# Overlapping the stages of a four-layer kernel, and moving the tokens and the maxima's transposition in its attention

**Profiler page.** One profiled execution on the slowest core, in us unless ns is written; L12 is line 12 of the kernel. 1 busy time (PEld: TensorE's weight loads), 2 busy tenths in 40 slices (PEclk: granted clock), 3 DMA queues, 4 the chain that ended last, 5 costly groups with the idle time before them and its releaser, 6 DMA issues.

```text
span 1621.3 us, 53478 instructions
## 1 busy us (share of the span) xinstructions
PE 1433.2 (88%) x22818; PEld 776.2 (48%) x22818; DVE 1250.0 (77%) x2555; ACT 1051.3 (65%) x1466; POOL 390.7 (24%) x266
## 2 busy tenths in 40 slices
PE   0699589999696589999999999999999999999996
PEld 0466345555596125544445544544445444454442
DVE  5688577888577488887888888888878888888862
ACT  0344266666363117787777777777777777787786
POOL 0500011110300402044152241440431513404111
PEclk9999799999797569999999999999999999999998
DMA  9000266665000441633724535436347255363432
GB/s 221 1 1 0 35 104 106 107 106 91 1 0 1 100 101 7 111 66 61 123 36 92 111 21 118 90 39 122 55 71 122 26 103 100 31 120 68 61 22 27
DMA packets 58858, 112.56 MB, mean 69 GB/s; under 512 B 20456, under 2 KB 44904, under 8 KB 58520
## 3 DMA queue, kind: packets, MB, share of 16 engines
q1 hardware_dynamic: 58296, 108.20, 40.2%
q0 software_dynamic: 352, 1.30, 0.3%
HBM read 54.29 MB, written 26.10 MB: 50 GB/s over the span
## 4 chain that ended last, share of the span: by engine, by line
PE 52%; DVE 15%; DMA 11%; ACT 7%; SPq 6%; issue 4%; POOL 4%; DVEq 0%; ACTq 0%; POOLq 0%
PE ps L1021 22%; PE ps L1098 10%; DVE arena L1445 8%; PE ps L933 5%; PE ps L908 4%; DMA arena<-arena 4%; PE ps L948 4%; DMA k_dram<-arena 2%; ACT arena L843 2%; ACT arena L722 2%; PE ps L995 2%; DMA q_dram<-arena 2%; DMA x<-x_in 2%; SPq L407 2%; SPq L438 2%
## 5 line engine op out<-in xcount | busy, mean ns | idle before, releaser
L1445 DVE TENSOR_REDUCE arena<-ps 128x1 f32<-128x392 f32 x1600 | 802.2, 555 | 161.8 <-PE ps L1021 161.5
L843 ACT ACTIVATE arena<-ps 112x784 f32<-112x784 f32 x896 | 699.1, 822 | 181.7 <-PE ps L1021 176.9
L1021 PE MATMUL ps<-arena 112*32 112x392 bf16 (+2 forms) x13312 | 705.2, 334 | 43.6 <-ACT arena L843 17.4
L1021 PEld LDWEIGHTS ps<-arena 112*32 112x32 bf16 (+2 forms) x13312 | 342.9, 95 | 463.6 <-DVE arena L1445 133.7
L1098 PE MATMUL ps<-arena 112*32 112x392 f32 x3584 | 375.9, 492 | 0.3 <-ACT arena L843 0.3
L622 POOL TENSOR_TENSOR arena<-arena 128x784 f32<-128x784 f32 x31 | 58.0, 1872 | 562.9 <-DMA arena<-arena 562.9
L933 PE MATMUL ps<-arena 96*128 96x392 f16 x768 | 142.2, 336 | 21.5 <-DMA arena<-arena 16.0
L722 ACT ACTIVATE arena<-ps,magic,arena 128x784 f32<-128x784 f32 x128 | 128.1, 1004 | 36.9 <-PE ps L933 36.6
L1098 PEld LDWEIGHTS ps<-arena 112*32 112x32 f32 x3584 | 110.8, 110 | 40.0 <-ACT arena L843 1.0
L933 PEld LDWEIGHTS ps<-arena 96*128 96x128 f16 x768 | 67.4, 98 | 94.9 <-ACT arena L722 29.7
L908 PE MATMUL ps<-arena 64*64 64x392 f32 x1152 | 102.2, 501 | 1.5 <-ACT arena L688 1.5
(11 more groups left out here) (132 smaller groups left out, 1178.9 us busy)
## 6 DMA issues: line engine op xcount, KB each, us to landing
arena<-arena SPq DMA_DIRECT2D x256, 84.2 KB, 2.7
arena<-q_dram SPq DMA_DIRECT2D x64, 294.0 KB, 4.9
arena<-k_dram SPq DMA_DIRECT2D x62, 294.0 KB, 4.6
q_dram<-arena SPq DMA_DIRECT2D x48, 196.0 KB, 6.8
k_dram<-arena SPq DMA_DIRECT2D x45, 196.0 KB, 4.0
x<-x_in SPq DMA_DIRECT2D x8, 784.0 KB, 21.1
out<-x SPq DMA_DIRECT2D x16, 392.0 KB, 5.2
arena<-arena SPq DMA_DIRECT2D x124, 49.0 KB, 6.2
```

The lines of the kernel that those rows point to most:

```text
L843: nc.scalar.activation(probs[w % 2][:, 2 * pair:2 * pair + 2, :], two(2 * place, rows=slice(0, TT)), ACT.Exp).then_inc(s_taken, 1)
L1021: last = nc.tensor.matmul(to[at:end, :], stationary[:, at:end], moving, start=start, stop=stop, tile_position=(0, at))
L1445: nc.vector.tensor_reduce(mx[img % 2][:, c, v:v + 1], scores, AX.X, ALU.max).then_inc(s_mf, 1)
```

**Starting point.**

| What | Value |
|---|---|
| Time, median of 3 runs | 1622.87 us (1622.33 to 1623.06) |
| The profiled execution: its time, and its span | 1624.22 us, 1621.3 us |
| TensorE matmul busy | 1433.2 us (88%) |
| VectorE busy | 1250.0 us (77%) |
| ScalarE busy | 1051.3 us (65%) |
| GpSimd busy | 390.7 us (24%) |
| Instructions | 53478 |

**Task.**

```python
def reference(x, ...):
    x = x + L0(gn(x))    # 3x3 convolution, weights mixed per image from 4 experts
    x = x + L1(gn(x))    # 3x3 convolution in 4 groups, 2-bit weights, partial sums quantised
    x = x + L2(gn(x))    # two DCTs, along the columns and along the rows
    x = x + L3(gn(x))    # attention with 4 heads over 784 tokens

def gn(v):               # 32 groups of 2 channels, per image
    return (v - mean(v)) / sqrt(var(v) + 1e-5)

def L0(x):
    h = relu(mean(x, (2, 3)) @ fc1_w.T)
    prob = softmax((h @ fc2_w.T + fc2_b).reshape(B, 4, 64) / sqrt(16), axis=1)
    return conv(x, einsum('bko,koihw->boihw', prob, weight))

def L1(x):               # per group g of 16 input channels
    w_p, w_n = lsq(relu(w), s_w, 0, 3), lsq(relu(-w), s_w, 0, 3)
    return sum_g lsq(conv(x_g, w_p), s_p, -128, 127) - sum_g lsq(conv(x_g, w_n), s_n, -128, 127)
    # lsq(v, s, a, b) = round(clip(v / s, a, b)) * s

def L2(x):
    return einsum('bchv,kh->bckv', einsum('bchw,vw->bchv', x, D), D)

def L3(x):
    xs = tokens(gn(x) * gn_w + gn_b)
    q, k, v = split(xs @ w_proj.T + b_proj)
    attn = softmax(einsum('bihk,bjhk->bijh', q, k) * sqrt(16), axis=2)
    h = einsum('bjhk,bijh->bihk', v, attn) @ w_out.T + b_out
    return h * sigmoid(h) + xs
```

**Modification.** The hardware loops of the first three stages are written out. Statistics are joined in groups of pairs (`STATS`) on VectorE by a shuffle of neighbouring partitions, with no matmul, and the groups are placed inside the stages. x's first quarter is loaded ahead of most parameters. The first steps of a stage are placed in the one before: normalisation and the first shifted copies in the last pairs of the first stage, the first DCT step ahead of the last sums, and attention's products of the first two pairs in the third stage (`PRODUCTS`), with their splits by GpSimd. In the second stage a convolution's 128 output rows are two matmuls of 64, the sums have two f16 parts instead of three bf16 parts, and are placed between convolutions. In attention GpSimd makes the later tokens, the maxima are joined by one reduction, transposed into a bank of the maxima's ring, and negated and split from PSUM by VectorE; ScalarE's copy of them goes. The diff, cut:

```diff
...
+        STATS = {"0a": (0, 4), "0b": (4, 8), "0c": (8, 16), "1a": (0, 12), "1b": (12, 16), "2a": (0, 12), "2b": (12, 16),
+                 "3a": (0, 4), "4a": (0, 4), "3b": (4, 12), "4b": (4, 12), "3c": (12, 16), "4c": (12, 16)}
...
+        FC1_PAIR, FC2_PAIR = {1: 1, 5: 2}, {2: 1, 6: 2}
+        PRODUCTS = {10: "q", 11: "k", 12: "v", 14: "q", 15: "k"}
...
+            sp.dma_start(par[:, 0:PARAMS_L1], params[:, 0:PARAMS_L1]).then_inc(s_par_l1, 16)
...
+                sp.wait_ge(s_pool, 5 + 4 * of)
                 store_parts(sp, s_stored[of], of)
+                sp.wait_ge(s_stored[of], 48)
+                stack_step(0, -3, of)
+                stack_step(1, -2, of)
             for of in range(2):
-                sp.wait_ge(s_stored[of], 96 - 48 * of)
-                stack_step(0, -1, None, of)
-
-            def spread(s, i):
-
...
+            def tokens(p):
+                pool.wait_ge(s_affine, 2 if p < 12 else 3)
+                nc.gpsimd.tensor_scalar(xs[:, :], xp(p), col(scale3, p), col(shift3, p), ALU.mult, ALU.add
+                                        ).then_inc(s_xs, 1)
...
+                if s + 1 < B and has_qk(s + 1):
+                    pool.wait_ge(s_s, at_ring(s, "v") + 1)
+                    pool.wait_ge(s_pool, n_pool(s))
+                    tokens((s + 4) // 2)
...
-            def take_mt(n, place, img):
-                act.wait_ge(s_s, n + 1)
-                if not isinstance(img, int) or img > 0:
-                    act.wait_ge(s_negm, img)
-                nc.scalar.activation(neg32[:, :], ps[0:NM, 2 * place, 0:128], ACT.Copy,
-                                     scale=-1.0).then_inc(s_taken, 1)
...
+            def l1_conv(p, u):
+                im, g = divmod(u, NG)
+                if g == 0:
+                    pe.wait_ge(s_shift[im], 32 * NG * (p + 1))
+                if 8 * p + u >= 2:
+                    pe.wait_ge(s_round, 8 * p + u - 1)
+                elif u == 1:
+                    pe.wait_ge(s_added, 3 * (NP - 1))
+                for c in range(2):
+                    for y in range(3):
+                        top = (y + c * HC) * WP
+                        rhs = shifted[im][:, g, top:top + HC * WP].rearrange("p (y x) -> p y x", x=WP)[:, :, 0:W]
+                        for at in (0, C):
+                            last = nc.tensor.matmul(ps[at:at + C, 2 * (u % 2) + c, 0:CH], w1[:, g, y, at:at + C],
+                                                    rhs, start=(y == 0), stop=(y == 2), tile_position=(0, at))
+                last.then_inc(s_psum1, 1)
+            def l1_sum(p, first, end):
                 bank = 4 + 2 * (p % 2)
-                pe.wait_ge(s_quant, lin(lambda q: 8 * (q + 1), p, i, 2))
-                if p >= 2:
-                    pe.wait_ge(s_sumx, lin(lambda q: q - 1, p, i, 2))
-                for c in range(2):
-                    for n in range(3 * NG):
-                        g, k = n // 3, n % 3
-                        for im in range(2):
-                            last = nc.tensor.matmul(
-                                ps[im * C:(im + 1) * C, bank + c, 0:CH], sdiag[:, k, g, :],
-                                quant[2 * (p % 2) + im][:, g, c * CH:(c + 1) * CH],
-                                start=(n == 0), stop=(n == 3 * NG - 1))
-                last.then_inc(s_sum, 1)
-
-            def l1(p, i):
-                l1_conv(p, i)
-                if p >= 1:
-                    l1_sum(p - 1, i)
-
-            pair_steps(l1, pe)
-            l1_sum(NP - 1, None)
-
-
-
-            group_stats(2)
-
-            def step2(k, q, p, i):
-
-                def at(n, m=1):
-                    return lin(lambda r: m * (r + q - p) + n, p, i, 2)
+                if first == 0:
+                    pe.wait_ge(s_quant, 8 * (p + 1))
+                    if p >= 2:
+                        pe.wait_ge(s_sumx, p - 1)
+                    elif p == 0:
+                        pe.wait_ge(s_added, 3 * NP)
+                for k in range(first, end):
+                    c, n = divmod(k, 2 * NG)
+                    g, half = divmod(n, 2)
+                    for im in range(2):
+                        last = nc.tensor.matmul(
+                            ps[im * C:(im + 1) * C, bank + c, 0:CH], sdiag[:, half, g, :],
+                            quant[2 * (p % 2) + im][:, g, c * CH:(c + 1) * CH],
+                            start=(n == 0), stop=(n == 2 * NG - 1), tile_position=(0, im * C))
+                if end == SUM_STEPS:
+                    last.then_inc(s_sum, 1)
+            SUM_STEPS = 4 * NG
+            SUM_AT = {3: (0, 3), 4: (3, 6), 5: (6, 9), 6: (9, 12), 7: (12, SUM_STEPS)}
+            def l1(p):
+                for u in range(2 * NG):
+                    l1_conv(p, u)
+                    if p >= 1 and u in SUM_AT:
+                        l1_sum(p - 1, *SUM_AT[u])
+            for p in range(NP):
+                l1(p)
...
+                    if k == 3 and p in PRODUCTS:
+                        product(p)
                     if 0 <= p - k < NP:
-                        step2(k, p - k, p, i)
...
+            def free_bank(n):
+                if n >= MAX_BANKS:
+                    pe.wait_ge(s_mf, n + 1 - MAX_BANKS)
+                return BANK_MAX + n % MAX_BANKS
...
+            def max_t(img):
+                bank = free_bank(nth_t(img))
+                pe.wait_ge(s_mx, img + 1)
+                nc.tensor.transpose(ps[0:NM, bank, 0:128], mx_all[:, :], P("ident")).then_inc(s_m, 1)
...
+            for p in range(NP + 3):
+                l2(p)
+                if p == 0:
+                    l1_sum(NP - 1, 0, SUM_STEPS)
+            pe.wait_ge(s_stack[0], stacked(1))
+            pe.wait_ge(s_e2[2], 2 * NP)
+            max_chunk(0, 0)
+            pe.wait_ge(s_v2, 2 * NP)
+            max_chunk(0, 1)
+            for m in range(1, NM + AHEAD):
+                if m == NM:
+                    pe.wait_ge(s_stack[1], stacked(1))
+                if m == units_before_t(0):
+                    max_t(0)
+                max_unit(m)
+            pe.wait_ge(s_e2[1], 2 * NP)
...
+                    if u == U_MT and s + 1 < B:
+                        max_t(s + 1)
...
+            def group_front(name, source, gm):
+                span = STATS[name]
+                n = slice(*span)
+                link(v.stream_shuffle(flat(swapped, span), flat(source, span), [k ^ 1 for k in range(32)]))
+                v.tensor_tensor(flat(both, span), flat(source, span), flat(swapped, span), ALU.add)
+                link(v.tensor_tensor(dev[:, n], source[:, n, 0], swapped[:, n, 0], ALU.subtract))
+                v.tensor_scalar(gm[:, n], both[:, n, 0], 0.5, None, ALU.mult)
+                link(v.scalar_tensor_tensor(tmp[:, n], dev[:, n], 0.25, dev[:, n], ALU.mult, ALU.mult))
+                link(v.scalar_tensor_tensor(tot[:, n], both[:, n, 1], 0.5, tmp[:, n], ALU.mult, ALU.add))
+                v.tensor_scalar(tot[:, n], tot[:, n], EPS, None, ALU.add).then_inc(s_var, 1)
...
+            for p in range(4):
+                early_stats(p)
+            group_front("0a", mv, gmean)
...
+            def l0(p):
+                if p == 0:
+                    group_back("0b", grstd)
+                    pool_inputs(1)
                 if p + 2 < NP:
-                    mix(p + 2, i)
-                dve.wait_ge(s_conv, lin(lambda q: q + 1, p, i, 2))
+                    mix(p + 2)
+                if 1 <= p <= 4:
+                    early_stats(6 + 2 * p)
+                    early_stats(7 + 2 * p)
+                if p == 4:
+                    group_front("0c", mv, gmean)
+                    group_back("0c", grstd)
+                    pool_inputs(2)
+                if p == 12:
+                    group_front("1a", mv, gmean)
+                if p == 13:
+                    group_back("1a", grstd)
+                    norm1(0)
+                if p == 14:
+                    norm1(1)
+                dve.wait_ge(s_conv, p + 1)
...
-            def join_max(img, m):
-                wait_apart(dve, s_mf, 2 * m)
-                v.tensor_tensor(mx_all[:, :], mx[img % 2][:, 0, :], mx[img % 2][:, 1, :], ALU.max).then_inc(s_mx, 1)
-            def split_max(n):
-                dve.wait_ge(s_taken, n)
-                link(v.tensor_copy(negm[:, 0, :], neg32[:, :]))
-                v.tensor_tensor(negm[:, 1, :], neg32[:, :], negm[:, 0, :], ALU.subtract).then_inc(s_negm, 1)
...
+            def join_max(img):
+                dve.wait_ge(s_mf, nth_chunk(NM * (img + 1) - 1, 1) + 1)
+                if img >= 1:
+                    dve.wait_ge(s_m, nth_t(img - 1) + 1)
+                v.tensor_reduce(mx_all[:, :], mx[img % 2].rearrange("p c n -> p n c"), AX.X, ALU.max).then_inc(s_mx, 1)
+            def split_max(img):
+                n = nth_t(img)
+                dve.wait_ge(s_m, n + 1)
+                if img >= 1:
+                    dve.wait_ge(s_neg_stored, 16 * img)
```

(190 more changed lines are left out.)

836 lines of the change are left out of this document (382 added, 454 removed).

**Effect.** Change in run time: -3.6%.

The changed kernel takes 1565.33 us (median, 1556.03 to 1569.44), against 1622.6 us: a ratio of 0.9639, with a 95% interval of 0.9594 to 0.9684. It is 57 us faster, 67 us slower than the 1498 us forecast and outside the range.

What follows compares the result with a forecast made beforehand. The prediction took TensorE to bound the kernel in steady attention, with other losses at the seams. Its gains, 22 + 23 + 3 + 16 + 36 + 25 = 125 us, took 1622.9 us to 1498 us, range 1468 to 1530 us.

Steps and rivals of the forecast that it cites:

- Start and first stage: First convolution near 35 us instead of 61.16 us; twelve pairs' statistics inside first stage cost about 4 us; gain 22 us.
- First seam: Between first and second stage: normalisation and shifted copies made two pairs ahead let convolutions follow at once; gain 23 us.
- Second stage: A third of the sums goes, but they delay the second image's shifted copies: about 13 us a pair; gain 3 us.
- Second seam: Between second and third stage: TensorE 5.65 us busy of 12; next stage's first steps brought forward; gain 16 us.
- Third seam and third stage: Before attention's first maxima: products, splits, stacking move into third stage; 44 us removed, about 8 us given back; gain 36 us.
- Attention: The transposition of the maxima no longer waits for the join: about 0.8 us an image, gain 25 us.
- The feared stall: In attention, GpSimd's tokens and the maxima's ring stall every image 4.5 us, 144 us in all; time then 1642 us.

**Why the prediction was wrong.**

The direction was right: the kernel is faster because the stages start earlier. The main cause of the measured outcome is the overlap at the start and the seams between stages: first convolution at 31.2 us instead of 61.2 us, the gap before the second stage 0.4 us instead of 19.5 us, before the third stage's first add 25.8 us instead of 39.2 us, and from the third stage's last add to attention's first maxima 2.1 us instead of 43.0 us. That is 103.4 us. The overlap is not free: with the work that fills the start and the last seam the first stage is 13.9 us and the third 19.4 us longer. The second stage is 13.0 us longer because its sums now stand between its convolutions. Attention gives 3.0 us.

Moving all statistics back ahead of the first stage made the kernel 12 us slower, and moving attention's first products back behind the third stage 10 us slower. The two middle seams are read from the traces and were not undone. Nor were the loops put back that the change writes out, so what that alone does to the time is not shown.

Point by point, the forecast sum was 125 us and the profiled span fell by 60.1 us:

- **Start and first stage, 22 us forecast, 16.1 us measured.** The start came earlier than estimated (31.2 us, not 35 us). The statistics moved into the stage were put at 4 us and cost more: the stage lasts 128.9 us instead of 115.0 us. Most of it is one pair that takes 16.2 us instead of 7.0 us, with VectorE behind: nearly all of the chain of waits from 60 to 77 us is VectorE's. The third group's square root stands in ScalarE's order ahead of the copies that TensorE waits for, so the backlog goes on to all. With all statistics ahead of the stage it lasts 118.3 us.
- **First seam, 23 us forecast, 19.1 us measured** from the last convolution to the next first one. The forecast also counted the low clock behind it. The granted clock was 0.84 and 0.87 in the two 13 us windows from 196 us before, and 1.00 and 0.86 in the two 12 us windows from 156 us after; what that is worth lies in the second stage's time and was not taken apart.
- **Second stage, 3 us gain forecast, 13.0 us loss measured.** This step failed in its size, though its mechanism was right. It said that sums placed between the second image's convolutions delay the refill of that image's buffers, and so put a pair at about 13 us. A pair took 13.8 us on average. The sums in one block behind the convolutions gave a kernel of 1535.51 us and a stage of 201.3 us, against 220.2 us in the changed kernel and 207.2 us before. The forecast took 7.4 us for the eight copies; in the cycle read they take 8.1 us, as one issue in them lasts 1.5 us instead of 0.59 us. Such a long issue comes about once in a pair (14 of 256, against 3 before).
- **Second seam, 16 us forecast, 13.4 us measured.** In this seam VectorE's small operations for the statistics wait behind GpSimd's fills of attention's buffers: one of them, over four columns, takes 3.62 us in place of about 0.17 us. That is no new cost, and so not what the forecast missed: before, a copy of the statistics lasted 2.66 us and a scaling 1.99 us behind the same fills (GpSimd's, from 412.4 to 423.1 us there). Why the seam gave 2.6 us less than forecast stays open.
- **Third seam and third stage, 36 us forecast, 21.5 us measured.** The seam gave 40.9 us, near the 44 us named. The stage's price was mis-sized: 19.4 us, not 8 us. With the products, their tokens and splits behind the stage it lasts 75.8 us instead of 92.5 us, so they cost 16.7 us.
- **Attention, 25 us forecast, 3.0 us measured.** This is the largest miss, and here the path was wrong. The forecast began with TensorE's own pieces filling almost all of the chain of waits in steady attention, and so took the transposition's wait for the join as time won, 0.8 us in every image. The wait did go. But TensorE has only 52% of the chain in the page before, and 49% between 700 and 1500 us, where transfers and their issues have 22%: every second image the chain runs through GpSimd's splits of q and k, their stores and their stacks. With less data in these stores and stacks the slower of two image steps fell from 32.67 to 31.60 us and the faster stayed. So the change won 0.8 us in the faster step (31.70 to 30.89 us), as forecast, and nothing in the slower (32.48 to 32.67 us; kernels with the same steady attention vary from 32.34 to 32.99 us): 7 us over 24 steps. The first four image steps take 6.1 us more (133.7 us, 127.6 before). The trace shows TensorE waiting there up to 3.5 us behind VectorE's small operations of the statistics group moved to these images; without that group's square roots they were no shorter (134.9 us), and the group itself was not moved back. The rate was misread as well: the 14.6 us are 0.6 us for each of some 25 images, and 0.8 us or more come out only with the 9.5 us of a second row for the same wait.
- **Tokens by GpSimd and the join as one reduction** leave the time as it is: with both undone the kernel took 1564.98 us. The slower step was then 0.9 us shorter and the faster 1.2 us longer. The feared stall, 4.5 us in every image from GpSimd's tokens and the transposition's turn in the maxima's ring, did not come: neither kind of steady step is more than 0.2 us longer on average than before.

The chain of waits before, in one slower image, shows the path that the attention step left out:

```profile
906.16 6.83 DMA q_dram<-arena
...
916.57 4.48 DMA k_dram<-arena
...
922.85 5.36 DMA arena<-arena
928.24 0.33 DVE arena L1460
```

What the stall in the second seam looks like, in the chain of waits after:

```profile
388.95 0.08 DVE dev L1272
389.04 0.02 issue
389.06 3.62 DVE gmean L1273
392.68 0.02 DVE tmp L1274
...
392.72 0.17 DVE tot L1275
...
392.92 2.44 DVE tot L1276
```

in the timeline of GpSimd:

```profile
387.30 11.11 POOL L582 MEMSET arena<- 32x3136 bf16 x4 [29.41 <-DVE x L1452]
398.47 4.04 POOL L585 MEMSET arena<- 112x896 f32 x4
```

and in the chain of waits before, behind the same fills:

```profile
415.17 2.66 DVE chan L1221
...
421.18 1.99 DVE tmp L1234
```

The small operations from 389 to 395 us lie inside the fills. The Trainium skill, SBUF — State Buffer, "SBUF: two separate sides", says that VectorE and GpSimd share one pair of ports as an exclusive lock, and that the second to come is blocked for the whole instruction of the first. It says so of VectorE's operations in a 2-port mode, and of those with two SBUF inputs only against a GpSimd operation that reads SBUF. The rows agree with it in kind: two `tensor_scalar` operations, with one input, lasted 3.62 and 2.44 us, while L1275 between them, with two inputs, took 0.17 us beside a fill, which reads nothing. They go further in length: the first fill ended at 390.0 us, and the operation begun beside it ended only with the second, at 392.7 us. That these two run in a 2-port mode is not shown by any row.

**What to carry to other kernels.**

Work moved into another stage to hide a seam must be priced against the engine that paces that stage: here the first and the third stage gave back 33 us of the 103 us won at the start and the seams, by VectorE's backlog and by the five products. Where a buffer is refilled after its last reader, independent work belongs into the refill and not between the readers; moving the sums there took 19 us off the stage, and the kernel's median fell by 30 us. A wait in the list is worth only its distance to the next wait on the same engine, so look for the chain that ends second before pricing its removal. An equal time after undoing two edits does not say that neither acts: here one kind of image step lost what the other won.

**What the runs showed of the hardware.**

With the loops written out, SyncE's issues in the second stage are at times long. Of its 256 shifted copies 14 took 1.1 to 1.95 us to issue, where the median is 0.59 us; before there were 3. In the trace each of these 17 begins within 0.5 us of a packet on the DMA queue marked "instruction" (q8). The DMA view from 240 to 296 us, after:

```profile
q1 hardware_dynamic: 4120, 5.54, 63.9%
q8 instruction: 4, 0.07, 0.6%
```

and the issues of that line over the kernel after (least, median, longest in ns):

```profile
L443 SPq DMA_DIRECT2D arena<-arena x256: 567/593/1954, 151.3 to 371.0; - x128
```

Four such packets fall in the 56 us of four pairs, one each. The Trainium skill, Runtime: NRT & Kernel Launch, "Instruction fetch mechanics", says that an engine's sequencer fetches its code by a DMA queue of its own in blocks, and that crossing a block's border is mostly hidden. Here it is not quite, if the fetch is the cause: a long issue takes about 0.9 us more than the others, once a pair, on a path of which the copies' issues are part. That cause is inferred from the coincidence; a version with the loop kept for SyncE alone was not tried.
